# The patch embedding of a pipelined step moved into one place in TensorE's order of work

### Which function is being tuned?

```python
h = einsum('bnk,ek->bne', patches(x), tok_W) + tok_b            # k = 768
h = concatenate([cls_tok, h], axis=1)
xn = layernorm(h)
sim = (xn Wq^T)(xn Wk^T)^T / 8
h = h + softmax(sim) @ xn
xn = layernorm(layernorm(h)) * gamma + beta                      # the block's norm and the expert layer's own
w = softmax over the top 2 of (xn @ Wr + br)
h = h + sum_e w_e * (gelu(xn @ W1[e] + b1[e]) @ W2[e] + b2[e])
```

### What does the change do?

The embedding's 24 matmul instructions of a step stand together, right behind the centering product (L396, L397), where its first two chunks already were. Everything else keeps its order on every engine. The steps t = -2 and t = -1 issue the same instructions as before; the other 30 steps that embed are affected. The signal `tok_done` goes out at the end of the run, as before.

```diff
--- before.py
+++ after.py
@@ -175,7 +175,6 @@
         PEELED_END = NQ - 2
         UNROLL = 4
         LOOP_START = 4 + (PEELED_END - 4) % UNROLL
-        EMBED = (range(0, 2), range(2, 3), range(3, 4), range(4, KC))
 
         def last_quad(count):
 
@@ -330,22 +329,20 @@
 
                     late = isinstance(t, int) and t == -1
 
-                    def embedding(part):
+                    def embedding():
                         if isinstance(t, int) and t == -2:
-                            if part == 0:
-                                pe.wait_ge(tok_w_loaded, 16 * 2)
-                        elif part == 0:
+                            pe.wait_ge(tok_w_loaded, 16 * 2)
+                        else:
                             if isinstance(t, int):
                                 pe.wait_ge(x_ready[p], 16 * ((t + 2) // 2 + 1))
                             else:
                                 pe.wait_ge(x_ready[p], 8 * (t - p) + 32)
                             wait(pe, h_lo_ready, t + 2)
-                        for c in EMBED[part]:
+                        for c in range(KC):
                             if isinstance(t, int) and t == -2 and c % PIECE == 0:
                                 pe.wait_ge((*first_pixels, x_ready[0])[c // PIECE], 16)
                             last = embed(c)
-                        if part == 3:
-                            last.then_inc(tok_done, 1)
+                        last.then_inc(tok_done, 1)
 
                     def scores(k):
 
@@ -399,15 +396,13 @@
                     if late:
                         first_biases()
                     if emb and not late:
-                        embedding(0)
+                        embedding()
                     if ln2:
                         pe.wait_ge(sq2_lo_ready, t)
                         wait(pe, xnT_ready, last_quad(t + 1))
                         nc.tensor.matmul(var_bank[:, 0:T], mean_r[:, :], sq2_hi[:, :], start=True, stop=False)
                         nc.tensor.matmul(var_bank[:, 0:T], mean_r[:, :], sq2_lo[:, :], start=False, stop=True)\
                             .then_inc(var2_done, 1)
-                    if emb and not late:
-                        embedding(1)
                     if att and not ln1:
                         scores(1)
                     if att:
@@ -422,16 +417,12 @@
                         if ln1:
                             scores(1)
                         transpose_probs(1)
-                    if emb and not late:
-                        embedding(2)
                     if ln1:
                         pe.wait_ge(xn_ready, t + 2)
                         nc.tensor.matmul(var_bank[:, 0:T], qk_block[:, :], xn[o][:, :], start=True, stop=True)\
                             .then_inc(z_done, 1)
                     if att:
                         weigh(0)
-                    if emb and not late:
-                        embedding(3)
                     if att:
                         transpose_probs(2)
                         transpose_probs(3)
@@ -457,8 +448,7 @@
                     if att:
                         weigh(1)
                     if late:
-                        for part in range(len(EMBED)):
-                            embedding(part)
+                        embedding()
 
                 xt_now = None
                 def banks_free():
```

### What does the profiler show before the change?

One profiled execution on the slowest core, in us unless ns is written; L12 is line 12 of the kernel. 1 busy time (PEld: TensorE's weight loads), 2 busy tenths in 40 slices (PEclk: granted clock), 3 DMA queues, 4 the chain that ended last, 5 costly groups with the idle time before them and its releaser, 6 DMA issues.

```text
span 870.2 us, 18392 instructions
## 1 busy us (share of the span) xinstructions
PE 825.2 (95%) x5014; PEld 399.8 (46%) x5014; DVE 696.1 (80%) x1812; ACT 514.7 (59%) x1186; POOL 148.6 (17%) x260
## 2 busy tenths in 40 slices
PE   4999999999999999999986699999999999999997
PEld 2455555555555555555552233333334333433342
DVE  1589999999999999999983577777777777777776
ACT  1376676766766667667654355555555555555553
POOL 0123323233233332332321000000000000000000
PEclk9899999999999999999976799999999999999999
DMA  9445455364453544635000866776667766677662
GB/s 358 172 196 221 137 205 196 142 224 157 179 220 129 211 178 158 224 137 200 1 4 21 178 145 146 167 157 146 143 144 162 161 145 148 143 154 167 153 142 58
DMA packets 28541, 137.64 MB, mean 158 GB/s; under 512 B 15456, under 2 KB 19808, under 8 KB 20448
## 3 DMA queue, kind: packets, MB, share of 16 engines
q1 hardware_dynamic: 28512, 137.29, 54.5%
HBM read 130.00 MB, written 7.26 MB: 158 GB/s over the span
## 4 chain that ended last, share of the span: by engine, by line
PE 77%; DVE 12%; issue 6%; DMA 2%; SPq 1%; ACT 1%; DVEq 1%; POOL 0%; ACTq 0%
PE psum L475 22%; PE psum L483 21%; PE psum L321 12%; PE psum L371 7%; PE psum L385 3%; PE psum L359 3%; DVE nmax L682 3%; PE psum L429 3%; PE psum L406 2%; DVE sq_lo L766 1%; DVE xnT L831 1%; SPq L262 1%; DMA wb<-w_rows 1%; DVE is_max L713 1%; PE psum L418 1%
## 5 line engine op out<-in xcount | busy, mean ns | idle before, releaser
L598 ACT ACTIVATE gelu<-psum,b_full 128x788 f32<-128x788 f32 x256 | 221.2, 914 | 171.9 <-PE psum L475 171.8
L866 DVE SCALAR_TENSOR_TENSOR weighted<-psum,b_sb,wb 128x394 f32<-128x394 f32 x256 | 160.7, 628 | 114.8 <-PE psum L483 85.0
L475 PE MATMUL psum<-x,w_gamma 64*128 64x394 f32 x1024 | 207.1, 523 | 2.8 <-ACT gelu L598 2.5
L483 PE MATMUL psum<-gelu,w_sb 128*64 128x394 f32 x1024 | 200.0, 512 | 7.3 <-DVE weighted L866 7.3
L321 PE MATMUL psum<-xt,tok_w_sb 128*64 128x392 f32 x768 | 154.9, 514 | 7.3 <-DMA xt<-x_in 7.3
L475 PEld LDWEIGHTS psum<-x,w_gamma 64*128 64x128 f32 x1024 | 89.0, 188 | 118.7 <-ACT gelu L598 79.2
L882 DVE TENSOR_TENSOR result<-weighted,result 128x394 f32<-128x394 f32 x224 | 125.4, 560 | 0.1
L483 PEld LDWEIGHTS psum<-gelu,w_sb 128*64 128x64 f32 x1024 | 62.8, 137 | 128.4 <-issue 96.4
L524 ACT ACTIVATE probs<-psum,nmax 99x197 f32<-99x197 f32 x256 | 109.4, 435 | 15.4 <-DVE nmax L682 11.8
L907 POOL TENSOR_TENSOR probs<-probs,rsums 99x394 f32<-99x394 f32 x64 | 54.8, 856 | 209.8 <-DVE rsums L687 209.8
L938 POOL COPY x<-xn_store 128x394 f32 (+1 forms) x32 | 16.5, 517 | 352.7 <-PE psum L475 352.7
(11 more groups left out here) (92 smaller groups left out, 920.4 us busy)
## 6 DMA issues: line engine op xcount, KB each, us to landing
xt<-x_in SPq DMA_DIRECT2D x31, 2352.0 KB, 8.6
wb<-w_rows SPq DMA_DIRECT2D x64, 788.0 KB, 9.0
tokens_out<-result SPq DMA_DIRECT2D x32, 197.0 KB, 8.0
w_rows<-w_turned SPq DMA_DIRECT2D x192, 4.0 KB, 5.4
xt<-x_in SPq DMA_DIRECT2D x3, 784.0 KB, 7.0
h_store<-w_in SPq DMA_DIRECT2D x1, 512.0 KB, 6.4
w_rows<-w_turned SPq DMA_DIRECT2D x32, 0.2 KB, 3.8
w_rows<-w_turned SPq DMA_DIRECT2D x32, 0.4 KB, 3.7
```

Of the source, the lines that this page charges most:

```text
L475: last = nc.tensor.matmul(z1_banks[e % 2][:, half, 0:T], w1_gamma[a:b, e, :], x2[p][a:b, :], start=True, stop=True)
L483: last = nc.tensor.matmul(y_bank[e % 4][D * half:D * half + D, 0:T], w2_sb[:, e, :], gelu[e % 4][:, half, :], start=True, stop=True)
L598: nc.scalar.activation(gelu[e % 4][:, :, :], z1_banks[e % 2][:, :, 0:T], ACT.Gelu, bias=b1_full[:, e:e + 1]).then_inc(gelu_ready, 1)
L866: nc.vector.scalar_tensor_tensor(weighted[e % 2][:, :], y_bank[e % 4][:, 0:T], b2_sb[:, e:e + 1], wb[p][:, e, :], ALU.add, ALU.mult)\
```

### What were the times without the change?

| what | value |
|---|---|
| time, median of 3 runs | 874.62 us (872.95 to 876.72) |
| time of the profiled execution, its span | 872.72 us, 870.2 us |
| TensorE (PE) busy | 825.2 us, 95% of the span |
| VectorE (DVE), ScalarE (ACT), GpSimd (POOL) busy | 80%, 59%, 17% |
| mean granted TensorE clock | 0.973 of full speed |
| L359 of step after step starts at | 202.83 us, 216.28 us, 229.76 us |

### What happened to the run time?

New time over old: 1.0581, so slower.

The kernel with the embedding in one run took 925.39 us (922.96 to 926.67, 4 runs) against 873.83 us before: a ratio of 1.0581, 95% interval 1.0546 to 1.0615, 51.6 us slower.

The account below looks back on a forecast made before the run. The prediction took TensorE as at work almost throughout the first stage; 29 full steps and a shorter one at 1.8 us give 53 us, and 875 + 53 is about 927 us. It expected 926 us, range 906 to 942 us.

Parts of the forecast that it names:

- the embedding products had been filler: First stage, TensorE: embedding pieces fill the time of the norm and softmax chains; PE stands still only 0.24 us a step.
- the second variance would be 3.1 us late: Second norm's variance product L406: behind 16 more embedding instructions it starts near 209.1 instead of 206.01, 3.1 us later.
- the 0.20 us for each embedding instruction: Length of one embedding instruction on TensorE, read from four between 206.57 and about 207.38; 16 take 3.2 us.
- the first variance and all behind it would be 2.3 to 2.4 us late: First norm's variance 2.3 us late; the stretch through logarithm, xn and query-key product has no slack, about 2.4 us late.
- the delay of 2.4 us, less 0.9 us of slack at the third transposes: Second pair's probabilities: GpSimd ended 0.9 us before PE took them up, so 2.4 us of delay leaves about 1.6 us.
- VectorE's own order would make 1.8 us of it: VectorE's normalization, second norm and copy of the transposes make some 1.8 us of delay by the step's last product.
- nothing is given back in the first part of the next step: Start of the next step: its first part is PE's own work, so it starts later by the full delay, 1.8 us.
- the expert stage and the end stay as they are: After the first stage: the expert stage stays as it is, adding nothing to the 53 us.
- the forecast 53 us: Whole first stage: 29 full steps and a shorter one at 1.8 us each give 53 us.
- The forecast's way to the other side: ScalarE and VectorE work ahead, chains close up by 2 us: step 13.2 us, 868 us; chance of over 0.5% faster 0.02.
- The prediction took TensorE for what bounds the step: First stage: TensorE has work at almost every moment, standing still only 0.24 us of a 13.46 us step.

### Why was the prediction right in its time, and where its terms were off?

The main cause of the 51.6 us is where the embedding stands in TensorE's order, not its amount and not that it is one run. VectorE is busy 12.7 to 12.9 us of each step (from about 120 us on), whatever the order. In before, the four later chunks filled times in which TensorE had to wait for the other engines anyway; ahead of the variance products they hold up ScalarE's logarithm, the exponential behind it and with it VectorE, which then stands 2.1 us in every step. That route isn't the only one: with the second norm's variance left ahead of the four chunks the kernel still took 922.17 us, and VectorE stood 1.7 us for the maxima of the second scores, which were then behind them. The runs that show the position as the cause: with those four chunks left out a step took 13.02 us, with them spread over the old places 13.46 us, with them in the run 15.03 us. Broken in two, with all of it still ahead of the variances, the embedding gave 15.16 us (930.62 us). An unbroken block of 16 instructions gave 13.99 us ahead of the variances, with two chunks left in their gaps, and 15.63 us behind the variances: the length of the run doesn't decide.

VectorE's stops account for every version within 0.4 us:

| place of the embedding | step, us | marked waits of VectorE, us a step | step less waits |
|---|---|---|---|
| four places (before) | 13.46 | 0.3 | 13.2 |
| only the last place moved to the front | 13.99 | 0.8 | 13.2 |
| only the middle places moved | 14.09 | 0.8 + 0.3 | 13.0 |
| all moved, second variance left in its place | 14.97 | 1.7 | 13.3 |
| all in one run at the front (the change) | 15.03 | 2.1 | 12.9 |
| the same position, two runs | 15.16 | 1.6 + 0.7 | 12.9 |
| last four chunks behind both variances | 15.63 | 2.5 | 13.1 |
| last four chunks left out | 13.02 | none | 13.0 |

This table adds up what VectorE did; it is no test, and no run changed VectorE's work. But its work grew by itself, by 0.08 to 0.24 us a step, from about 105 to 120 us on: above all, one comparison of the router early in its step (L713 of before, is_max) takes 0.84 us instead of 0.73. Why stays open. In the kernels in which TensorE waits 0.2 to 0.3 us for VectorE's squares ahead of the second variance, the step grew: from 12.77 to 13.02 us with four chunks left out, from 13.20 to 13.45 in before, from 14.84 to 14.97 with the second variance left in its place, from 15.41 to 15.63 with four chunks behind both. With four or six chunks ahead of the second variance it grew by at most 0.04 us, in the changed kernel from 15.00 to 15.02, and VectorE's stop shrank there from 2.32 to 2.12 us. So in before the step hangs on VectorE's early work, and in the changed kernel on the run. An early step of the changed kernel:

```profile
95.64 0.17 DVE L677 RECIPROCAL rsums<-psums 99x2 f32<-99x2 f32 x1 [2.32 <-ACT probs L514]
```

Point by point:

- That the embedding products had been filler, and that without them TensorE waits for xn and then for the probabilities: right. The waits are there with 0.69 and 0.47 us. The Trainium skill, "Perfetto Trace Analysis", section "Optimization Strategy", has the matching way of working: find the gaps on the engine, and the instruction whose semaphore ends each. It also says there that where the most-contended engine changes over time, interleaving those stretches may help. This trace agrees: in the run TensorE is busy 4.10 of 4.10 us, behind it (215.50 to 223.62 us) VectorE is busy 7.66 of 8.12 us, and four chunks cost 0.44 us of a step in the gaps and 2.01 us in the run.
- That the second variance would be 3.1 us late: too much. It was 2.3 us late (5.50 us into the step against 3.18). The term that failed is the 0.20 us for each embedding instruction, read from a group of four; in a long run they take 0.17 us (24 in 4.10 us). The longer a group, the less for each: 4 take 0.81 us and 8 take 1.42 us in before. That makes 0.5 of the 0.8 us; the rest is the first two chunks, which take 1.37 us within the run instead of 1.54, and rounding.
- That the first variance and all behind it would be 2.3 to 2.4 us late: it was 2.0 us (215.50 - 208.59 = 6.91 us into the step against 207.75 - 202.83 = 4.92). A part of these 2.0 us comes from a wait that the prediction didn't have: both variances use one PSUM bank, and the first norm's product has to wait 0.42 us until ScalarE has read the second's.
- That the delay of 2.4 us, less 0.9 us of slack at the third transposes, would leave 1.6 us (it is 1.5), and VectorE's own order would make 1.8 us of it: 1.57 us was measured, and two terms missed in opposite directions. The delay was 2.0 us and the slack 0.8 us, so the third transposes came 1.2 us late (11.87 us into the step against 10.69). VectorE's order then added 0.4 us rather than 0.2: the fourth transposes have less slack and wait 0.16 us for its normalization, and the product behind them came 1.6 us late (13.05 us against 11.47). In the early steps, of 13.20 us in before, the change did cost 15.00 - 13.20 = 1.80 us.
- That nothing is given back in the first part of the next step: right. From the first scores to the embedding it is 1.40 us in both (204.23 - 202.83, 209.99 - 208.59), and all undisturbed steps take 15.02 to 15.04 us from the tenth on.
- That the expert stage and the end stay as they are: half right. The expert stage took 405.4 us before and 405.7 after. But two steps took 15.7 us, and from the last centering product to the first expert product it was 518.41 - 481.18 = 37.23 us against 464.80 - 432.41 = 32.39 us before, 4.8 us more, because TensorE's clock fell earlier and more often. Between the first and the last centering product the profiled executions differ by 49.3 us, against the forecast 53 us; the 4.8 us behind it filled the sum up again. (The two profiled spans differ by 53.9 us, the medians by 51.6 us.) The time of 926 us is thus right by the mechanism, but that it came within 1 us of 925.39 us is luck: terms that were too large and costs that were left out cancelled.
- The forecast's way to the other side, ScalarE and VectorE using the run to work ahead, failed at one instruction: each did work ahead, until its fixed order came to what the run held back (ScalarE 1.89 us, VectorE 2.12 us of standing still).
- The prediction took TensorE for what bounds the step. It is only as busy as the others allow: without four chunks it was busy 10.94 of 13.05 us. That VectorE, with 12.8 us of work in 13.45, is a bound too, and the one that stays when TensorE's work shrinks, wasn't in the prediction, and it is why the last four chunks behind both variances, where they seemed harmless to the norm, gave the slowest kernel of all, 938.8 us.

### What carries over to other kernels?

In a software pipeline with fixed orders, independent work on the busiest engine was worth most here in the places where that engine would wait; gather it in one block and the block delays every engine whose next instruction stands behind it. Before moving such work, look in the timeline for the engine with the least spare time of a step (here VectorE, 0.65 us) and for the first instruction in its order that needs something from behind the block: the length of that stop, less what the engine stood before, was the price of a step here within 0.3 us. A high busy share of TensorE doesn't mean that its amount of work bounds the step; leaving part of it out shows it in one run.

### What did the runs show of the hardware that was not expected?

The granted clock of TensorE fell to half within some steps, in all five that were found right after the wait of 0.7 us for xn, which stands in every other step too. Such a step of the changed kernel, PE's timeline, and the windows of about a step's length before and around it (the granted clock is the figure behind POOL's):

```profile
367.21 0.59 PE L368 MATMUL psum<-mats_sb,probs 99*99 99x99 f32 x4
368.49 1.53 PE L422 MATMUL psum<-xn,qk_block 128*128 128x394 f32 x2 [0.69 <-DVE xn L785]
369.95 1.58 PE L382 MATMUL psum<-probsT,xnT 98*64 98x197 f32 x8
```

```profile
344.00:359.00 15.00, 13.24 (x94) 7.86 (x94) 12.68 (x42) 9.11 (x29) 4.13 (x7) 1.00 0.44 162
359.00:374.50 15.50, 14.35 (x92) 8.27 (x91) 12.54 (x41) 9.22 (x29) 4.06 (x7) 0.89 0.43 157
```

L422 takes 1.53 us instead of 0.93, L382 1.58 instead of 0.89, and the step is 15.67 us long instead of 15.02; this happened twice in the profiled execution of the changed kernel, once with the middle places moved (15.72 instead of 14.09 us), and twice, at 18.98 instead of 15.16 us, with the embedding in two runs. From 30 us on, no full step of before or of the other kernels had it. The Trainium skill, "TensorE: Matmul & The Clock Gate", Part 1, has two levels, 1.2 and 2.4 GHz, set by how busy the engine has been; the granted clock of 0.50 and 1.00 in this trace agrees with the two levels. What set them off here these runs don't settle, as said below.

The last such fall was the dearer one. At the end of the first stage both kernels run out of embedding work, and the clock falls to half until the expert stage. In before it fell at about 447.6 us, behind the last step with the query-key product; after, already at about 484.7 us, within that step. First a window of before, then those of the kernel after, the last two finer around the fall:

```profile
447.60:447.90 0.30, 0.23 (x3) 0.18 (x4) 0.30 (x4) 0.28 (x2) 0.00 (x0) 0.50 0.10 13
```

```profile
480.30:484.00 3.70, 2.09 (x14) 1.18 (x12) 3.67 (x12) 2.64 (x9) 1.03 (x2) 1.00 0.00 0
484.00:488.00 4.00, 3.58 (x18) 2.37 (x18) 2.94 (x9) 3.23 (x11) 0.84 (x1) 0.59 0.05 6
488.00:497.00 9.00, 8.79 (x42) 5.91 (x40) 6.11 (x22) 2.80 (x11) 2.22 (x5) 0.50 0.02 4
484.50:484.90 0.40, 0.30 (x4) 0.13 (x2) 0.40 (x2) 0.40 (x2) 0.00 (x0) 0.80 0.06 8
484.90:485.30 0.40, 0.25 (x1) 0.28 (x2) 0.34 (x2) 0.40 (x3) 0.00 (x0) 0.50 0.02 2
```

That step, from centering product to the next scores, took 497.01 - 481.18 = 15.83 us, where before it took 444.37 - 432.41 = 11.96 us with the same instructions. Up to the fall the two had nearly the same waits of PE, 1.62, 0.18 and 0.24 us in before and 1.61, 0.17 and 0.25 us after, and before then waited 0.69 us for xn too and kept the full clock (1.00 from 432.40 to 444.40 us). So these waits alone don't decide it. Why the clock fell in these executions just there stays open.
